# Dividing the softmax rows on VectorE ahead of the transposes, with the instruction lists in a new order

### What is the reference?

```python
x = x + attn(layernorm(x))              # gated recurrence along each sequence
x = x + xattn(layernorm(x), ctx)        # one sequence at a time
x = x + ffn(layernorm(x))               # layer norm, ternary weights, bias

def attn(x):
    r, f, c = silu(x @ Wr), sigmoid(x @ Wf), silu(x @ Wc)
    h = associative_scan(lambda a, b: (a.f * b.f, b.f * a.c + (1 - b.f) * b.c), (f, c), axis=1)
    return r * rmsnorm(h, ln_scale) @ Wo

def xattn(input1, input2):              # (256, 512) each
    theta, phi, g = theta_w @ input2 + theta_b, phi_w @ input1 + phi_b, g_w @ input1 + g_b   # (128, 512)
    p = softmax(theta.T @ phi, axis=-1)                                                      # (512, 512)
    t = (p @ g.T).T                                                                          # (128, 512)
    h = relu((t - t.mean()) * rsqrt(t.var() + eps) * ln_gamma + ln_beta)   # statistics over the whole tile
    return out_w @ h + out_b + input2
```

### Which lines change?

VectorE inverts the sum of each row tile as soon as its exponentials are there and multiplies the 128x512 tile of exponentials by it, before the transposes. The transposes of the inverses, their copy and the division of the result go; the statistics and the gamma step read the attention's result in its PSUM bank. The second half of the first two x loads is issued from ScalarE's queue, ahead of the small columns. Three waits become finer (the first of GpSimd's scan levels, the second statistic, the output product's bank). All engines' lists, in the start, the step and the tail, are in a new order.

```diff
-                for c in range(2):
+                for c in range(1 if isinstance(t, int) and t < 2 else 2):
                     sp.dma_start(batches(x_in[part(c), :, :]), x_rows[c][:, bass.ds(t * 2, 2), :]).then_inc(x_here, 16)
...
+            def load_half_x(t):
+                need(act, xt_mm, t * KT)
+                act.dma_start(batches(x_in[part(1), :, :]), x_rows[1][:, t * 2:t * 2 + 2, :]).then_inc(x_here, 16)
...
-            def rinv_copy(n):
-                act.wait_ge(rinv_t, n + 1)
-                need(act, t_x_done, n)
-                act.activation(rinv_bc[:, :], SC[0][:, :], ACT.Copy).then_inc(rinv_bc_done, 1)
...
             def start():
+                load_half_x(0)
+                load_columns()
                 w_high(F, 0, prob[:, 0, :])
+                w_high(F, 1, prob[:, 1, :])
+                w_high(F, 2, prob[:, 2, :])
                 norm_x(0, 0)
                 norm_x(0, 1)
...
             def turn_prob(n, j):
                 for k in range(KT):
                     if j == 0:
-                        pe.wait_ge(exp_done, n * KT + (k + 1))
+                        pe.wait_ge(prob_done, n * KT + (k + 1))
...
-            def turn_rinv(n):
-                pe.wait_ge(rinv_done, n + 1)
-                pe.wait_ge(pt_lo_done, n * KT + 1)
-                for k in range(KT):
-                    mm = pe.transpose(SC[0][:, k * P:(k + 1) * P], rinv[:, k:k + 1].to_broadcast([P, P]), ident[:, :])
-                mm.then_inc(rinv_t, 1)
...
                 score_high(n0, 0, 3)
-                score_low(n0, 2)
                 score_low(n0, 3)
-                gates(i, 20, 3)
+                gates(i, 18, 4)
                 turn_prob(n0, 0)
...
-                gates(i, 38, 3)
+                gates(i, 36, 5)
                 turn_prob(n1, 0)
...
-            def row_norm(n):
-                dve.wait_ge(exp_done, n * KT + KT)
-                dve.reciprocal(rinv[:, :], rsum[:, :]).then_inc(rinv_done, 1)
+            def row_norm(n, k):
+                dve.wait_ge(exp_done, n * KT + (k + 1))
+                dve.reciprocal(rinv[:, k:k + 1], rsum[:, k:k + 1]).then_inc(rinv_done, 1)
+
+            def scale_prob(n, k):
+                dve.wait_ge(rinv_done, n * KT + (k + 1))
+                dve.tensor_scalar(prob[:, k, :], prob[:, k, :], rinv[:, k:k + 1], None, ALU.mult).then_inc(prob_done, 1)
...
-            def t_divide(n):
-                dve.wait_ge(at_lo, n * KT + KT)
-                dve.wait_ge(rinv_bc_done, n + 1)
-                dve.tensor_tensor(gt[:, :], W[4][:, :], rinv_bc[:, :], ALU.mult).then_inc(t_x_done, 1)
-
             def t_stats(n):
-                dve.wait_ge(t_x_done, n + 1)
-                dve.bn_stats(t_raw[:, :], gt[:, :]).then_inc(t_raw_done, 1)
+                dve.wait_ge(at_lo, n * KT + KT)
+                dve.bn_stats(t_raw[:, :], W[4][:, :]).then_inc(t_raw_done, 1)
...
                 row_max(n1, 2)
+                row_norm(n1, 0)
                 row_max(n1, 3)
+                row_norm(n1, 1)
                 up_product_c(dve, i, 2)
+                scale_prob(n1, 0)
+                row_norm(n1, 2)
+                scale_prob(n1, 1)
+                row_norm(n1, 3)
                 up_left(i, 2)
+                scale_prob(n1, 2)
+                scale_prob(n1, 3)
```

More of the change, by code:

```diff
@@ L468, in start @@
                 load_weight(fin[:, :, :], rows(wc)[:, 2:4, :], w_here[C][1])
+                load_wide()
+                load_ffn()
+                load_projection(0)
                 load_weight(res[:, :, :], rows(wr), w_here[R])
+                load_projection(1)
                 load_x(1)
-                load_ffn()
-                load_wide()
+                load_projection(2)
+                first_ctx()
+                load_wo()
                 load_out_w()
[L474 to L478, removed]
                 first_res(0)
@@ L723, in _, with load_columns @@
             col = lambda v: v.rearrange("(k p) -> p k", p=P)
[L724 to L730, removed]
+            def load_half_x(t):
+                need(act, xt_mm, t * KT)
+                act.dma_start(batches(x_in[part(1), :, :]), x_rows[1][:, t * 2:t * 2 + 2, :]).then_inc(x_here, 16)
+            def load_columns():
+                with nc.allow_non_contiguous_dma(reason="vectors of a few hundred elements, once"):
+                    for dst, src in ((theta_bc, theta_b), (phi_bc, phi_b), (g_bc, g_b), (scale_bc, ln_scale),
+                                     (beta_c, ffn_beta), (gamma_c, ffn_gamma)):
+                        act.dma_start(dst, col(src)).then_inc(small_here, 16)
+                    for c in range(2):
+                        act.dma_start(out_bc[part(c), :], out_b.rearrange("(k c s) -> c k s", c=2, s=ST)[c])\
+                           .then_inc(small_here, 16)
             def norm_x(t, q):
@@ L914, in start @@
+                xt_high(0, 0)
                 xt_high(0, 1)
                 xt_high(0, 2)
+                w_high(C, 2, fin[:, 0, :])
+                w_high(C, 3, fin[:, 1, :])
                 xt_high(0, 3)
-                w_high(C, 1, cx[:, 1, :])
-                w_high(C, 2, fin[:, 0, :])
+                load_half_x(1)
+                pj_row(0, 0)
                 gate_f(0, 0)
-                w_high(C, 3, fin[:, 1, :])
+                pj_row(0, 1)
+                f_less(0, 0)
                 w_high(R, 0, res[:, 0, :])
-                f_less(0, 0)
+                w_high(R, 1, res[:, 1, :])
@@ L923, in start @@
+                pj_row(1, 0)
+                pj_row(1, 1)
                 gate_c(0, 0)
-                w_high(R, 1, res[:, 1, :])
+                gate_f(0, 1)
                 f_full(0, 0)
                 w_high(R, 2, res[:, 2, :])
-                w_high(R, 3, res[:, 3, :])
[L928 to L934, removed]
+                gate_c(0, 1)
@@ L935, in start @@
+                pj_row(2, 0)
+                gate_f(0, 2)
+                f_less(0, 1)
+                pj_high(0)
+                pj_row(2, 1)
+                f_full(0, 1)
+                gate_c(0, 2)
+                f_less(0, 2)
+                gate_f(0, 3)
+                f_full(0, 2)
+                f_less(0, 3)
+                w_high(R, 3, res[:, 3, :])
+                gate_c(0, 3)
+                f_full(0, 3)
                 norm_x(1, 0)
-                f_less(0, 2)
+                gate_r(0, 0)
@@ L952, in start @@
[L952 to L957, removed]
+                pj_high(1)
+                gate_r(0, 2)
+                norm_x(1, 3)
+                ctx_high(0, 0)
+                xt_high(1, 0)
+                gate_r(0, 3)
+                wo_high(1)
+                wq_copy(0)
+                wo_high(2)
+                xt_high(1, 1)
+                wo_high(3)
@@ L1006, in step @@
                 exp(n0, 3)
+                norm_f(n1, 1, 0)
                 pt_high(n0, 0)
                 pt_high(n0, 1)
+                gate_f(i, 2)
                 pt_high(n0, 2)
+                pt_high(n0, 3)
+                fx_high(n1, 1, 0)
+                gate_c(i, 2)
                 f_less(i, 2)
[L1011 to L1014, removed]
+                f_full(i, 2)
                 norm_f(n1, 1, 1)
                 fx_high(n1, 1, 1)
-                f_full(i, 2)
                 gate_f(i, 3)
@@ L1021, in step @@
                 f_full(i, 3)
+                centre_c(n0, 0, 0)
                 gate_c(i, 3)
+                centre_c(n0, 0, 1)
                 square_c(n0, 0, 0)
-                centre_c(n0, 0, 0)
-                centre_c(n0, 0, 1)
-                square_c(n0, 0, 1)
                 z_high(n0, 0)
                 z_high(n0, 1)
+                square_c(n0, 0, 1)
                 z_high(n0, 2)
                 z_high(n0, 3)
+                ctx_high(n1, 0)
                 if more: norm_x(i + 1, 0)
-                gt_copy(n1, 1)
-                gate_r(i, 0)
-                ctx_high(n1, 0)
                 if more: norm_x(i + 1, 1)
                 ctx_high(n1, 1)
+                gt_copy(n1, 1)
+                if more: norm_x(i + 1, 2)
                 phi_high(n1)
@@ L1045, in step @@
                 pt_high(n1, 1)
+                pt_high(n1, 2)
+                if more: norm_x(i + 1, 3)
+                pt_high(n1, 3)
+                gate_r(i, 0)
                 gate_r(i, 1)
[L1047 to L1051, removed]
                 gate_r(i, 2)
@@ L1090, in step @@
                 square_b(m1, 1, 1)
+                if more: f_less(i + 1, 0)
+                if more: f_less(i + 1, 1)
+                if more: f_full(i + 1, 0)
                 if more: f_full(i + 1, 1)
             def tail(n0, n1):
+                gt_copy(n0, 0)
                 phi_high(n0)
                 theta_high(n0)
-                gt_copy(n0, 0)
                 g_high(n0)
+                norm_f(n1, 1, 0)
                 exp(n0, 0)
@@ L1101, in tail @@
                 exp(n0, 3)
+                norm_f(n1, 1, 1)
```

(195 more changed lines are left out.)

287 lines of the change are left out of this document (118 added, 169 removed).

### What does the profiler show before the change?

One profiled execution on the slowest core, in us unless ns is written; L12 is line 12 of the kernel. 1 busy time (PEld: TensorE's weight loads), 2 busy tenths in 40 slices (PEclk: granted clock), 3 DMA queues, 4 the chain that ended last, 5 costly groups with the idle time before them and its releaser, 6 DMA issues. The chain is left out here.

```text
span 770.9 us, 11857 instructions
## 1 busy us (share of the span) xinstructions
PE 719.1 (93%) x3362; PEld 569.0 (74%) x3362; DVE 614.6 (80%) x1303; ACT 458.4 (59%) x923; POOL 371.9 (48%) x502
## 2 busy tenths in 40 slices
PE   2897999999999999999999999999999999978784
PEld 2675787888778887888778887888778887756463
DVE  4787779995999779995999779995999768985664
ACT  4363486566665586556665586556665585445562
POOL 0134436554466436554466436564466445564121
PEclk9899999999999999999999999999999999999898
DMA  7620401132021400132021500132021200140011
GB/s 218 178 75 13 105 1 28 28 92 74 0 54 28 135 0 27 27 92 71 0 54 31 132 0 27 27 95 68 0 54 36 73 0 29 28 100 10 9 46 28
DMA packets 15863, 40.40 MB, mean 52 GB/s; under 512 B 4192, under 2 KB 4704, under 8 KB 15840
## 3 DMA queue, kind: packets, MB, share of 16 engines
q1 hardware_dynamic: 13664, 40.12, 19.0%
q10 hardware_dynamic: 2176, 0.01, 0.2%
HBM read 31.73 MB, written 8.39 MB: 52 GB/s over the span
## 5 line engine op out<-in xcount | busy, mean ns | idle before, releaser
L518 POOL TENSOR_TENSOR per_row<-per_row,minus_half 128x2 f32<-128x2 f32 (+1 forms) x48 | 43.1, 898 | 106.2 <-DVE per_row L1883 47.2
L580 POOL TENSOR_TENSOR fs<-fs 128x512 f32<-128x512 f32 x24 | 43.6, 1818 | 42.8 <-ACT fs L803 40.8
L868 ACT ACTIVATE prob<-work,per_row 128x512 f32<-128x512 f32 x64 | 43.2, 686 | 19.6 <-DVE per_row L1922 19.6
L1190 PE MATMUL z<-xt_hi,wr_hi 128*128 128x512 f32 x128 | 54.0, 422 | 0.0
L1190 PE MATMUL z<-xt_hi,wf_hi 128*128 128x512 f32 x128 | 53.0, 414 | 0.0
L615 POOL TENSOR_TENSOR fin<-res,bias_bc 128x512 f32<-128x512 f32 x32 | 43.0, 1346 | 20.7 <-DVE res L1983 17.2
L1213 PE MATMUL work<-wo_hi,pt_hi 128*128 128x512 f32 x128 | 51.1, 399 | 1.8 <-DVE wo_lo L1746 1.0
L1190 PE MATMUL z<-xt_hi,wc_hi 128*128 128x512 f32 x128 | 52.2, 408 | 0.0
L1193 PE MATMUL z<-xt_hi,wf_lo 128*128 128x512 f32 x128 | 51.6, 403 | 0.0
L1196 PE MATMUL z<-xt_lo,wf_hi 128*128 128x512 f32 x128 | 51.4, 402 | 0.0
L1193 PE MATMUL z<-xt_hi,wc_lo 128*128 128x512 f32 x128 | 51.1, 399 | 0.0
(11 more groups left out here) (194 smaller groups left out, 2294.3 us busy)
## 6 DMA issues: line engine op xcount, KB each, us to landing
x_in<-in_x_dram SPq DMA_DIRECT2D x16, 512.0 KB, 6.7
cx<-in_ctx_dram SPq DMA_DIRECT2D x32, 256.0 KB, 3.7
res<-in_x_dram SPq DMA_DIRECT2D x32, 256.0 KB, 3.9
out_dram<-fin SPq DMA_DIRECT2D x32, 256.0 KB, 3.1
prob<-in_L_attn_Wf_dram SPq DMA_DIRECT2D x1, 1024.0 KB, 9.1
res<-in_L_attn_Wr_dram SPq DMA_DIRECT2D x1, 1024.0 KB, 12.6
prob<-in_L_ffn_weight_dram SPq DMA_DIRECT2D x1, 1024.0 KB, 8.8
res<-in_L_attn_Wo_dram SPq DMA_DIRECT2D x1, 1024.0 KB, 5.1
```

Source lines behind the costliest of these rows:

```text
L518: pool.tensor_tensor(out_ap, in_ap, minus_half[:, 0:width], ALU.pow).then_inc(done, 1)
L580: pool.tensor_tensor(fs[:, 0, :], fs[:, 0, :], fs[:, e, :], ALU.add).then_inc(hsq_done, 1)
L868: act.activation(prob[:, k, :], SC[k][:, :], ACT.Exp, bias=nmax[:, k:k + 1], accum_out=rsum[:, k:k + 1]).then_inc(exp_done, 1)
L1190: pe.matmul(bank[:, :], w_hi[m][:, k, cut], xt_hi[:, k, :], start=(k == 0), stop=False)
```

### How long did it take before?

| what | before |
|---|---|
| median of 3 runs | 773.51 us |
| profiled execution, its own time / its span | 772.67 us / 770.9 us |
| TensorE busy | 719.1 us (93%), 3362 matmuls |
| VectorE busy | 614.6 us (80%) |
| ScalarE busy | 458.4 us (59%) |
| GpSimd busy | 371.9 us (48%) |
| mean granted TensorE clock | 0.98 |

### What was predicted before the run?

The prediction took TensorE to bound the loop, busy 179.75 of 180 us. Its terms summed as 773.5 - 6.0 + 1.5 - 0.4 - 2.6 = 766 us, with 760 to 772 us in 8 of 10 cases.

### Did it help?

The edit cost 1.5% of the run time.

The changed kernel takes 783.93 us (median of 4 runs, 781.79 to 789.24) against 774.3 us for the kernel before beside it: a ratio of 1.0147, 95% interval [1.0122, 1.0173]. It is slower by 1.5%; 766 us was forecast. The profiled execution took 783.64 us, with a span of 781.8 us.

The account below looks back on a forecast made before the run.

Parts of the forecast that it names:

- TensorE sets the loop's time: Loop: TensorE busy 179.75 of 180 us, so the transposes removed there are worth 6.0 us if other engines deliver in time.
- a short wait ahead of the transposes: Loop, both softmaxes: multiplies now stand between exponentials and transposes, 0.7 us at least; 1.5 us deducted for waits left.
- room for 3.8 us more a step: Loop, VectorE: added multiplies and reciprocals less one division, about 1.9 us per softmax, fit into idle 28 us of 180.
- One or two more gate chunks cover the multiplies: Loop, TensorE: one or two more gate chunks ahead of the transposes cover the multiplies' delay of 0.7 us at least.
- The first x on two queues lands 3 us earlier: Start: split load lands 3 us earlier; TensorE's start gets most of it, unless the weights then come last.
- The start and the end: Start: most of 3 us gained; tail: two transpose blocks worth at most 0.9 us, multiplies' delay and removed division cancel.
- The way to the other side: Second softmax: scan work between multiplies delays transposes about 1.5 us in seven steps, no start gain: 778 us; slower 0.08.

### Why was the prediction wrong?

The main cause of the slower time: the new order lets GpSimd start work just ahead of two VectorE instructions that TensorE's score matmuls hang on, and each is held for about 1.1 us in every step. One is `shift_b`, which makes the offset of a layer norm: on two columns, it takes 1.24 us instead of 0.16 us beside `ctx_low`, GpSimd's low part of the context. The other is `up_left`, a piece of the scan on 1016 elements: it takes 2.29 us instead of 1.20 us beside `ctx_plus`, a sum on GpSimd. With GpSimd held back at both places, and the division still on VectorE, the changed kernel went from a ratio of 1.0147 to 1.0023 of the kernel before. With only the call of `ctx_plus` moved ahead, and nothing else of the change, the kernel before became slower by 0.99%, 0.64 to 1.33%.

The Trainium skill says, in "SBUF — State Buffer", section "Who interferes with whom", that VectorE and GpSimd share a pair of SBUF ports as an exclusive lock, and that a VectorE instruction with two SBUF inputs contends with a GpSimd instruction that reads SBUF. That the second blocks fully, for the whole of the other's instruction, it says of VectorE's two-port modes. The trace agrees and shows a hold of that kind here: `shift_b`, with two SBUF inputs, came 0.07 us behind `ctx_low` and ended when it ended.

The step's growth can be added up from the starts of TensorE's matmuls. The columns are the places where it waits: for theta_high, ScalarE's high part of theta, and phi_low, VectorE's low part of phi, both inputs of the scores; for `rh_low`, VectorE's low part of the scan's result; and at the transposes of the exponentials in the second softmax. Each has by how much the starts there lie further apart than usual, in us, read from one step of each kernel; 0.86 us is what the eight transposes of the inverses took before:

| kernel | theta_high | phi_low | `rh_low` | transposes of the exponentials | sum less 0.86 | step longer by |
|---|---|---|---|---|---|---|
| changed | 1.57 | 0.93 | 0.32 | 0 | 1.96 | 2.15 |
| changed, GpSimd's `ctx_low` held until `shift_b` is through | 0.51 | 0.96 | 0.32 | 0 | 0.93 | 1.06 |
| changed, GpSimd's `ctx_plus` put back where it was | 1.56 | 0 | 0.33 | 0.57 | 1.60 | 1.62 |
| changed, both of these | 0.50 | 0 | 0.32 | 0.55 | 0.51 | 0.58 |

Point by point:

- *TensorE sets the loop's time, so what leaves its list leaves the time, as long as the other engines still deliver.* The condition is what failed. A step went from 86.63 to 88.78 us. Eight transposes, about 0.86 us a step by the spacing of such blocks, did leave, but 2.3 us a step of waits came in (14.2 us between 90 and 640 us, 6.2 steps), 2.8 us by the starts, where there had been none.
- *The new order may leave a short wait ahead of the transposes, 1.5 us in all.* This is the step that went wrong. In the changed kernel's loop no wait for the multiplies shows. TensorE waited for theta_high (1.4 us a step) and phi_low (0.8 us a step), inputs of the scores, a stage ahead. The prediction looked for the price of the reordering only where the division stands, and took the rest of the new lists as neutral.
- *VectorE has room for 3.8 us more a step.* Right as a sum: its busy time rose from 73.1 to 76.5 us a step (151.90 and 155.02 us in 180 us), 3.4 us, and it idles still. But room on average says nothing of an instruction that waits for another engine's on the way to TensorE.
- *One or two more gate chunks cover the multiplies.* They did, in the changed kernel. The chunks come from a fixed stock: with the division put into the old order, and chunks moved ahead of the transposes to cover it, the statistics behind lost theirs, and the kernel took 791.82 us. With the old division in the new order it took 830.41 us. Division and order belong together, and neither run is the price of one alone.
- *The first x on two queues lands 3 us earlier, and TensorE's start gets most of it.* No row stood behind the 3 us. It landed 0.5 us earlier (8.16 for 8.66 us), and TensorE began at 14.94 us instead of 14.86 us, since VectorE's new list puts two weight splits in the way of the normalisation. The issue of one such load took at least 0.60 us on its queue in the kernel before. The Trainium skill says, in "DMA: Bandwidth & Descriptors", section "Issuing engines are not separate DMA queues", that transfers started by several engines share the same DMA engines, and only the time to issue them is saved; the 0.5 us agree.
- *The start and the end.* The profiled start was 3.1 us shorter, the end 3.7 us longer, and neither is settled. The changed kernel with `ctx_plus` moved back, which has the same start, reached the same matmul (the first mean of squares) at 88.36 us, not 85.43 us, with a granted clock of 0.91 instead of 1.00 between 20 and 40 us. The kernel before with `ctx_plus` moved ahead, which has the old end, took 165.3 us from its seventh such matmul to the end, against 161.0 us before, and only about 1 us of this is its own.
- *The way to the other side: in the second softmax scan work keeps the transposes waiting for the multiplies, 1.5 us a step, 778 us.* The time came near by luck, for the changed kernel has no such wait. The mechanism is real all the same: with `ctx_plus` put back, those transposes take 0.55 us a step longer, because a scan product ahead of the multiplies is held beside GpSimd (0.95 us for 0.41 us). In the changed kernel that product runs free.

What stays open: with both collisions gone the step is at 87.21 us, 0.6 us over the kernel before although it has 0.86 us less to do. The table finds that loss in three places, the transposes (0.55 us), theta_high (0.50 us) and `rh_low` (0.32 us). Two of them are VectorE instructions beside GpSimd ones again, by the trace; `rh_low` took up to 1.78 us, and 0.68 us without company. At theta_high four conversions of the forget gate stand ahead of phi_high on ScalarE. Moving any of these was not tried.

### What carries over to other kernels?

When lists are reordered, go through the pairs of VectorE and GpSimd instructions that the new order sets side by side, and look at what each VectorE instruction of them releases: a two-column instruction on the critical chain can cost as much as GpSimd's whole tile. Count on such a hold to move rather than go: putting `ctx_plus` back gave `up_left` its 1.09 us again and the step only 0.53 us, because the next scan product was held instead. Idle time on an engine is not slack for an instruction that is waited for. If a reordering costs time, one semaphore wait or one call put back tells in a run which pair it was.

### What did the runs show of the hardware?

Holds of VectorE beside GpSimd are in the kernel before too, without a wait of TensorE: its product `rh_product` took 1.67 us from 345.67 us on, when GpSimd had work from 342.78 to 348.49 us, and 0.69 us shortly before (0.93 us on the mean, and 0.68 us in the kernel after). What the reordering changed is which instructions are held.

A hold can also fall on an instruction with a single SBUF input. With `shift_b` let through first, a later small instruction of VectorE, the mean on two columns (`mean_b`), ran beside the second `ctx_low` and took 1.32 us instead of 0.17 us (VectorE, kernel with `ctx_low` behind `shift_b`). The step kept its gain of 1.09 us all the same.

```profile
267.99 0.16 DVE L1875 SCALAR_TENSOR_TENSOR per_row<-per_row 128x2 f32<-128x2 f32 x1 [0.99 <-POOL per_row L516]
...
269.57 1.32 DVE L1864 TENSOR_SCALAR per_row<-per_row 128x2 f32<-128x2 f32 x1
```

GpSimd seems to be held in its turn, as far as its rough spans tell: `ctx_plus` took 1.61 us where it collides with VectorE in the kernel after, and 1.28 and 1.29 us at other places of the same step.
